# A recurrent scan on one core: eight steps' scaled keys written at once, and GpSimd's state-query product laid out with the row index innermost

## The chip, the cores and the metric

The kernel runs on one core of one Trainium2 chip. The metric is the time of the device for one execution, in microseconds (us); lower is better. TensorE is written PE (its weight loads PEld), VectorE DVE, ScalarE ACT, GpSimd POOL, SyncE SP. A span is the time from the first to the last instruction.

## What is computed

The block is a cross-attention, then a recurrent cell scanned over 32 time steps, then a mixture of eight experts, each added to the running `x`. The change touches the scan alone, which in the reference is:

```
S0 = zeros(batch, nb, n, n)            # batch 64, nb 4 blocks, n 32
def step(S, (logits_t, k_t, v_t, beta_t, q_t)):
    kn        = k_t / (norm(k_t) + 1e-06)
    retrieved = einsum('bnij,bnj->bni', S, kn)
    delta     = v_t - retrieved
    outer     = delta[..., :, None] * kn[..., None, :]
    S_upd     = tanh(beta_t[..., None] * S + outer)
    S_new     = (1 - w) * S + w * S_upd          # w from a top-2 router
    Sq        = einsum('bnij,bj->bni', S_new, q_t)
    out_t     = sum over blocks of sm * Sq * Sq * sigmoid(Sq)
```

## The kernel before

Every engine has its own program, written by hand, and the programs meet only at semaphores; there is no scheduler. Each of the 128 partitions holds one batch row and one pair of blocks, so that the state `S` is 128 partitions x 2 blocks (`g` = 0, 1) x 32 x 32 numbers, in two buffers that alternate with the step (`pos % 2`). The instructions of one step and one block have 1024 elements in a partition.

For step `t` and block `g` the work is:

- DVE `keys` (L1036) multiplies the raw keys of a step (both blocks, 64 numbers in SBUF, in `rowf`) by the inverse norms (`nrm3`, SBUF) into `bank0`, which lies in PSUM. It is called once a step, for the step after the present one, between the two halves of the step.
- DVE `state_keys` (L1048): `P1 = S * key`, waiting for the key (`knp_ok`) and for the state of that block (`st_ok`, raised by `blend`).
- PE `retrieve` (L446, L448) sums `P1` in PSUM; DVE `delta` (L1060) ends the sum, DVE `outer` (L1065) multiplies by the key into the pair of PSUM banks `pair[g]`, DVE `argument` (L1074) adds `A`.
- ACT `tanh` (L665), then DVE `blend` (L1055), which writes the new state and so releases the next `state_keys` of its block. ACT also scales the old state into `SP` (L670).
- POOL `beta_state` (L813) makes `A = S * beta`, POOL `query_state` (L822) makes `QP = S_new * query`. In `A` the second factor is constant along the innermost index. Both factors of both products are in SBUF. The order on POOL is A(t+1, 0), A(t+1, 1), QP(t, 0), QP(t, 1).
- ACT `beta_query` (L659, L660) copies the beta and the query of a step into `now`, after QP of two steps before has read that buffer (`qp_ok`); A(t+1, 0) waits for it.
- PE `readout` (L460) sums `QP` of two steps before into `bank3`, 16 times 128 columns; ACT `sq_out` (L653) copies that to `SQ2` (inside the tile `xcn`), and DVE adds its two halves after the scan (L1107).

The order of DVE in a step is this, and it is what the change edits:

```
state_keys(t, pos, 0)
blend(t - 1, pos - 1, 1)
keys(t + 1, pos + 1)
state_keys(t, pos, 1)
delta(t, 0); outer(t, pos, 0); argument(t, 0)
delta(t, 1); outer(t, pos, 1)
blend(t, pos, 0)
argument(t, 1)
```

Outside the scan, POOL's L754 (`qbd`) and L769 (`pv`) are products of 128 elements whose second factor is constant along the innermost index; the first factor of L754 is read with a stride of 64 elements (256 bytes), that of L769 is contiguous. DVE's L972 and L973 compare two views of `rowf`, and POOL's L796 squares a view of it: all in SBUF.

The order of ACT in a step is SP(g0), SP(g1), tanh(t, 0), beta_query(t + 1), sq_out(t - 2), tanh(t, 1).

Of the kernel before, what the change touches and what calls it, by code (L numbers as in the profile page):

```python
# [14 lines left out]
T = 32  # L15
# [11 lines left out]
N_ST = 32  # L27
BLK = 4
G2 = 2
# [27 lines left out]
def build(nc, xT, ctxT, cst_d, w1_d, w2_d, out_d, sorted_d):  # L57
    fp32, uint32 = mybir.dt.float32, mybir.dt.uint32
    ALU = mybir.AluOpType
# [3 lines left out]
    with ExitStack() as ctx:  # L63
        def sb(name, shape, dtype=fp32):
            return ctx.enter_context(nc.sbuf_tensor(name, shape, dtype))

        def sem(name):
            return ctx.enter_context(nc.semaphore(name))

        bank = [ctx.enter_context(nc.psum_tensor(f"bank{i}", [128, 512], fp32)) for i in range(4)]  # L70
# [9 lines left out]
        def C(name):  # L80
            return cst[:, COL[name][0]:COL[name][1]]

        x = sb("x", [D, TOK])
# [15 lines left out]
        rowf = sb("rowf", [128, T, ROWF])  # L99
# [9 lines left out]
        nrm3 = sb("nrm3", [128, T * G2])  # L109
# [15 lines left out]
        S = sb("S", [128, 2, G2, N_ST, N_ST])  # L125
# [3 lines left out]
        QP = sb("QP", [128, 2, G2, N_ST, N_ST])  # L129
        now = sb("now", [128, 2, 3, N_ST])  # L130
# [3 lines left out]
        SQ2 = xcn[:, :, :].rearrange("p k (t x) -> p k t x", t=T)  # L134
# [53 lines left out]
        knp_ok, p1_ok, pr_mm, dlt_ok, outer_ok, arg_ok, tanh_ok, st_ok = (  # L188
            sem(n) for n in ("knp_ok", "p1_ok", "pr_mm", "dlt_ok", "outer_ok", "arg_ok", "tanh_ok", "st_ok"))
        step_in = sem("step_in")  # L190
        bs_ok, qp_ok, sq_mm, sq_sb = (sem(n) for n in ("bs_ok", "qp_ok", "sq_mm", "sq_sb"))
# [82 lines left out]
        def _(pe):  # L274
# [178 lines left out]
            def readout(t, pos, half):  # L453

                if half == 0:
                    pe.wait_ge(qp_ok, 2 * t + 2)
                    if pos >= 1:
                        pe.wait_ge(sq_sb, t)
                for m in range(16 * half, 16 * half + 16, 2):
                    last = mm(bank[3][:, 0:4 * N_ST], C("ident"),  # L460
                              QP[:, pos % 2, :, :, m:m + 2].rearrange("p g i j -> p (g i) j"),
                              start=(m == 0), stop=(m == N_ST - 2))
                if half:
                    last.then_inc(sq_mm, 1)

            def step(t, pos):
                for g in range(G2):
                    retrieve(t, g)
                if pos >= 2:
                    for half in range(2):  # L470
                        readout(t - 2, pos - 2, half)
# [6 lines left out]
            for t in range(T - 2, T):  # L478
                for half in range(2):
                    readout(t, t, half)  # L480
# [92 lines left out]
        def _(act):  # L573
# [76 lines left out]

            def sq_out(t, pos):
                act.wait_ge(sq_mm, t + 1)
                nc.scalar.copy(SQ2[:, :, bass.ds(t, 1), :].rearrange("p k o x -> p (o x) k"),  # L653
                               bank[3][:, 0:4 * N_ST].rearrange("p (x k) -> p x k", k=2)).then_inc(sq_sb, 1)

            def beta_query(t, pos):
                if pos >= 2:
# [9 lines left out]
            def step(t, pos):  # L667
                for g in range(G2):
                    act.wait_ge(st_ok, 2 * t + g + 1)
                    af(SP[:, g, :, :], S[:, pos % 2, g, :, :], ACT.Copy,  # L670
                       scale=omw[:, bass.ds(t, 1), g])
                tanh(t, 0)
                if pos < T - 1:
                    beta_query(t + 1, pos + 1)
                if pos >= 2:
                    sq_out(t - 2, pos - 2)
                tanh(t, 1)
# [21 lines left out]

            sigmoid(0)  # L700
            sq_out(T - 2, T - 2)
            sigmoid(1)
            sigmoid(2)
            sq_out(T - 1, T - 1)
            summed_out(0)
            sigmoid(3)
# [38 lines left out]
        def _(pool):  # L745
# [71 lines left out]
            def query_state(t, pos):  # L817
                for g in range(G2):
                    pool.wait_ge(st_ok, 2 * t + g + 3)
                    if pos >= 2 and g == 0:  # L820
                        pool.wait_ge(sq_mm, t - 1)
                    pool.tensor_tensor(QP[:, pos % 2, g, :, :], S[:, (pos + 1) % 2, g, :, :],  # L822
                                       now[:, pos % 2, 2:3, :].to_broadcast([128, N_ST, N_ST]),
                                       ALU.mult).then_inc(qp_ok, 1)

            def step(t, pos):
                if pos < T - 1:
                    beta_state(t + 1, pos + 1)
                query_state(t, pos)
# [26 lines left out]
        def _(dve):  # L856
            v = nc.vector
# [174 lines left out]
            def flat(ap):  # L1032
                return ap.rearrange("p i j -> p (i j)")

            def keys(t, pos):
                v.tensor_tensor(bank[0][:, pos % 2 * 64:pos % 2 * 64 + 64].rearrange("p (g j) -> p g j", g=G2),  # L1036
                                rowf[:, bass.ds(t, 1), 0:64].rearrange("p o (g j) -> p (o g) j", g=G2),
                                nrm3[:, bass.ds(G2 * t, G2)].unsqueeze(2).to_broadcast([128, G2, N_ST]),
                                ALU.mult).then_inc(knp_ok, 1)

            def key_rows(pos, g):
                c = pos % 2 * 64 + g * N_ST
                return bank[0][:, c:c + N_ST].unsqueeze(1).to_broadcast([128, N_ST, N_ST])

            def state_keys(t, pos, g):
                dve.wait_ge(knp_ok, t + 1)
                dve.wait_ge(st_ok, 2 * t + g + 1)
                v.tensor_tensor(P1[:, g, :, :], S[:, pos % 2, g, :, :], key_rows(pos, g), ALU.mult).then_inc(p1_ok, 1)  # L1048

            def blend(t, pos, g):  # L1050
                n = 2 * t + g + 1


                dve.wait_ge(tanh_ok, n)
                v.scalar_tensor_tensor(flat(S[:, (pos + 1) % 2, g, :, :]), pair[g][:, :, :].rearrange("p a f -> p (a f)"),  # L1055
                                       wown[:, bass.ds(t, 1), g], flat(SP[:, g, :, :]), ALU.mult, ALU.add).then_inc(st_ok, 1)

            def delta(t, g):
                dve.wait_ge(pr_mm, 2 * t + g + 1)
                v.tensor_reduce(dlt[:, g, :], bank[1 + g][:, 0:4 * N_ST].rearrange("p (i m) -> p i m", m=4), AX.X,  # L1060
                                ALU.add).then_inc(dlt_ok, 1)

            def outer(t, pos, g):
                dve.wait_ge(dlt_ok, 2 * t + g + 1)
                v.tensor_tensor(pair[g][:, :, :].rearrange("p a (i j) -> p (a i) j", j=N_ST),  # L1065
                                dlt[:, g, :].unsqueeze(2).to_broadcast([128, N_ST, N_ST]), key_rows(pos, g),
                                ALU.mult).then_inc(outer_ok, 1)

            def argument(t, g):
                n = 2 * t + g + 1  # L1070
                dve.wait_ge(outer_ok, n)
                dve.wait_ge(bs_ok, n)
                psg = pair[g][:, :, :].rearrange("p a (i j) -> p (a i) j", j=N_ST)
                v.tensor_tensor(psg, psg, A[:, g, :, :], ALU.add).then_inc(arg_ok, 1)  # L1074

            def step(t, pos):
                state_keys(t, pos, 0)
                if pos >= 1:
                    blend(t - 1, pos - 1, 1)
                if pos < T - 1:  # L1080
                    keys(t + 1, pos + 1)
                state_keys(t, pos, 1)
                delta(t, 0)
                outer(t, pos, 0)
                argument(t, 0)
                delta(t, 1)
                outer(t, pos, 1)
                blend(t, pos, 0)
                argument(t, 1)

            keys(0, 0)
            for t in range(4):
                step(t, t)
            with dve.Fori(2, T // 2 - 1) as i:
                for u in range(2):
                    step(2 * i + u, 4 + u)
            for t in range(T - 2, T):
                step(t, t)
            blend(T - 1, T - 1, 1)


# [221 lines left out]
```

## Time and profile before

| what | value |
|---|---|
| median of 3 runs | 875.62 us (869.03 to 876.12) |
| the profiled execution | 875.36 us |
| its span | 873.2 us (2.16 us lie outside it) |
| mean granted clock of PE | 0.940 |
| the scan in it | 409.1 to 744.9 us, 335.8 us for 32 steps |
| busy share of the span, DVE, POOL, PE, ACT | 68%, 57%, 80%, 51% |

The scan is a little over a third of the span. Since the busy shares are means over three quite different stages, what counts for this change is read inside the scan. In the rows an operation stands as output `<-` inputs, the names of tiles without their numbers: `P` is `P1`, `bank` in L1036 is `bank0`, `pair` the banks of `outer` and `argument`, `rowf` the raw rows, `nrm` the inverse norms. A start is counted from the start of the span. A DVE row can start up to 0.1 us ahead of the end of the one in front of it.

### The profile page before, as it was taken

To read this page: it belongs to the slowest core of one execution; us is meant where nothing else is said; L and a number is where in the kernel's file an instruction comes from. 1 tells how busy PE (TensorE), PEld (TensorE's weight loads), DVE (VectorE), ACT (ScalarE), POOL (GpSimd) and SP (SyncE) were. 2 spreads that over 40 slices of the span, in tenths; PEclk is the share of its full clock that TensorE was granted. 3 is DMA by queue.
4 is the path that set the end of the run, shared out by engine and by line. 5 is a ranking of instruction groups with operands and counts; after the bars stand their busy time and mean duration, and the time that the engine had idled before them with its cause. 6 is when DMAs were issued, how large, how long until landed. Compare 5 with 4: busy or idle time off the path is not lost.

```text
span 873.2 us, 17864 instructions
## 1 busy us (share of the span) xinstructions
PE 696.9 (80%) x6147; PEld 571.4 (65%) x6147; DVE 590.6 (68%) x958; ACT 442.8 (51%) x1102; POOL 501.3 (57%) x384
## 2 busy tenths in 40 slices
PE   7798888888888888794587888877878888890697
PEld 4466666666666666463487777777777777690596
DVE  3345454444545444458999999999999999832375
ACT  2556666666666666243345444455444444330364
POOL 0345555555555555216578888888788888205344
PEclk9689999999999999997799999999999999966699
DMA  4001010100110016700000000000000000204331
GB/s 150 19 19 31 25 24 24 30 24 24 28 27 24 24 30 116 105 1 1 1 0 2 0 0 0 0 0 0 0 0 0 0 0 0 97 7 157 95 94 51
DMA packets 27045, 26.90 MB, mean 31 GB/s; under 512 B 5152, under 2 KB 25120, under 8 KB 26640
## 3 DMA queue, kind: packets, MB, share of 16 engines
q1 hardware_dynamic: 25520, 22.99, 10.7%
q0 software_dynamic: 1504, 3.62, 1.2%
q8 instruction: 13, 0.21, 0.1%
q14 instruction: 8, 0.07, 0.0%
HBM read 18.44 MB, written 8.17 MB: 30 GB/s over the span
## 4 chain that ended last, share of the span: by engine, by line
PE 41%; DVE 35%; issue 16%; ACT 3%; POOL 2%; DVEq 2%; DMA 1%; POOLq 0%; ACTq 0%; SPq 0%
DVE P L1048 8%; DVE pair L1065 8%; PE pair L346 7%; DVE pair L1074 7%; PE bank L357 7%; PE bank L325 5%; PE bank L373 5%; PE bank L333 2%; DVE S L1055 2%; POOL sorted_dram L846 2%; PE bank L446 2%; PE bank L376 2%; DVE dlt L1060 2%; ACT rowf L607 1%; PE bank L335 1%
## 5 line engine op out<-in xcount | busy, mean ns | idle before, releaser
L446 PE MATMUL bank<-P,cst 128*128 128x128 f32 x1024 | 151.7, 295 | 82.9 <-DVE P L1048 82.9
L760 POOL TENSOR_TENSOR rowf<-rowf,rinv 128x1028 f32<-128x1028 f32 x64 | 121.6, 1900 | 151.1 <-DVE rinv L901 151.1
L446 PEld LDWEIGHTS bank<-P,cst 128*128 128x128 f32 x1024 | 130.4, 200 | 94.8 <-DVE P L1048 94.8
L607 ACT ACTIVATE rowf<-pair,nmx 128x257 f32<-128x257 f32 x256 | 119.2, 471 | 98.0 <-DVE nmx L890 95.0
L813 POOL TENSOR_TENSOR A<-S,now 128x1024 f32<-128x1024 f32 x64 | 122.3, 1912 | 70.5 <-DVE S L1055 45.3
L822 POOL TENSOR_TENSOR QP<-S,now 128x1024 f32<-128x1024 f32 x64 | 150.4, 2371 | 1.3 <-PE bank L460 0.8
L890 DVE TENSOR_REDUCE nmx<-pair 128x2 f32<-128x514 f32 x128 | 88.3, 691 | 67.4 <-PE pair L346 67.4
L460 PE MATMUL bank<-QP,cst 128*128 128x128 f32 x1024 | 120.2, 273 | 2.0 <-POOL QP L822 1.4
L460 PEld LDWEIGHTS bank<-QP,cst 128*128 128x128 f32 x1024 | 117.3, 188 | 2.3 <-POOL QP L822 1.6
L665 ACT ACTIVATE pair<-pair 128x1024 f32<-128x1024 f32 x64 | 64.6, 1009 | 103.9 <-DVE pair L1074 100.9
L895 DVE COPY rowf<-bank 128x512 f32<-128x512 f32 x64 | 44.3, 692 | 105.5 <-PE bank L357 105.5
L346 PE MATMUL pair<-Ksb,qbd 32*128 32x257 f32 x512 | 91.7, 442 | 1.8 <-ACT Ksb L595 1.8
L1055 DVE SCALAR_TENSOR_TENSOR S<-pair,wown,SP 128x1024 f32<-128x1024 f32 x64 | 82.0, 1282 | 2.9 <-ACT pair L665 1.1
L357 PE MATMUL bank<-cst,rowf 128*128 128x128 f32 x512 | 82.0, 284 | 0.0
L670 ACT ACTIVATE SP<-S,omw 128x1024 f32<-128x1024 f32 x64 | 73.1, 1144 | 15.0 <-DVE S L1055 15.0
L1065 DVE TENSOR_TENSOR pair<-dlt,bank 128x1024 f32<-128x1024 f32 x64 | 78.7, 1229 | 2.2
L1074 DVE TENSOR_TENSOR pair<-pair,A 128x1024 f32<-128x1024 f32 x64 | 78.5, 1227 | 1.1
L357 PEld LDWEIGHTS bank<-cst,rowf 128*128 128x128 f32 x512 | 60.1, 143 | 28.5 <-issue 22.3
L1048 DVE TENSOR_TENSOR P<-S,bank 128x1024 f32<-128x1024 f32 x64 | 77.6, 1213 | 0.1
L373 PE MATMUL bank<-rowf,Vsb 128*32 128x128 f32 x1024 | 42.0, 281 | 41.5 <-issue 22.3
L373 PEld LDWEIGHTS bank<-rowf,Vsb 128*32 128x32 f32 x1024 | 26.3, 110 | 65.5 <-issue 63.6
L346 PEld LDWEIGHTS pair<-Ksb,qbd 32*128 32x128 f32 x512 | 38.9, 189 | 21.9 <-issue 10.8
(169 smaller groups left out, 1087.7 us busy)
## 6 DMA issues: line engine op xcount, KB each, us to landing
ctxr<-in_ctxT_dram SPq DMA_DIRECT2D x64, 129.0 KB, 2.1
sorted_in<-sorted_dram SPq DMA_DIRECT2D x23, 129.0 KB, 2.1
sorted_dram<-cst SPq DMA_DIRECT2D x2, 1472.0 KB, 16.2
S<-in_w_dram SPq DMA_DIRECT2D x1, 2048.0 KB, 7.9
xcn<-in_w_dram SPq DMA_DIRECT2D x1, 2048.0 KB, 7.9
out_dram<-cst SPq DMA_DIRECT2D x1, 1472.0 KB, 16.8
cst<-in_cst_dram SPq DMA_DIRECT2D x1, 1343.0 KB, 8.3
x<-in_xT_dram SPq DMA_DIRECT2D x4, 256.0 KB, 5.1
```

Source lines behind the costliest of these rows:

```text
L346: last = mm(bank[4 + g][:, 0:S_CTX], qbd[r, pos % 2, :, :], Ksb[r, pos % 2, :], start=True, stop=True)
L357: last = tr(bank[half][:, k * 128:(k + 1) * 128], P[:, pos % 4, 2 * half + g, c * KCH:(c + 1) * KCH], C("ident"))
L373: mm(heads(g), Vsb[:, pos % 4, c, 32 * g:32 * g + 32], PT[:, g // 2, g % 2, c, :], start=(c == 0), stop=False)
L446: last = mm(part, C("minus"), P1[:, g, :, m:m + 4], start=(m == 0), stop=(m == N_ST - 4))
L460: last = mm(bank[3][:, 0:4 * N_ST], C("ident"), QP[:, pos % 2, :, :, m:m + 2].rearrange("p g i j -> p (g i) j"), start=(m == 0), stop=(m = ...
L607: last = af(P[:, pos % 4, g, :], bank[4 + g][:, 0:S_CTX], ACT.Exp, bias=nmx[:, pos % 2, g:g + 1], accum_out=rsum[:, pos % 2, g:g + 1])
L760: pool.tensor_tensor(P[:, pos % 4, :, :], P[:, pos % 4, :, :], rinv[:, pos % 2, :].unsqueeze(2).to_broadcast([128, NG, S_CTX]), ALU.mult). ...
L813: pool.tensor_tensor(A[:, g, :, :], S[:, pos % 2, g, :, :], now[:, pos % 2, g, :].unsqueeze(2).to_broadcast([128, N_ST, N_ST]), ALU.mult). ...
L822: pool.tensor_tensor(QP[:, pos % 2, g, :, :], S[:, (pos + 1) % 2, g, :, :], now[:, pos % 2, 2:3, :].to_broadcast([128, N_ST, N_ST]), ALU.m ...
L1048: v.tensor_tensor(P1[:, g, :, :], S[:, pos % 2, g, :, :], key_rows(pos, g), ALU.mult).then_inc(p1_ok, 1)
L1065: v.tensor_tensor(pair[g][:, :, :].rearrange("p a (i j) -> p (a i) j", j=N_ST), dlt[:, g, :].unsqueeze(2).to_broadcast([128, N_ST, N_ST]), ...
L1074: v.tensor_tensor(psg, psg, A[:, g, :, :], ALU.add).then_inc(arg_ok, 1)
```

## The change

`keys` is called once for eight steps, at the start of the step whose number is a multiple of eight, ahead of `state_keys` of block 0. It has two instructions, one for each block, of 8 x 32 elements, and fills all of `bank0`. `key_rows` reads at `pos % 8` in place of `pos % 2`. DVE's loop holds eight steps in place of two (the first eight are written out). POOL's `QP` is stored as [j, i] (i, the row index, innermost): the state is read with a stride of 32 elements (128 bytes), and the query is constant along the innermost index. `readout` and `sq_out` read and write accordingly; what is computed stays the same.

```diff
 PE readout
-                              QP[:, pos % 2, :, :, m:m + 2].rearrange("p g i j -> p (g i) j"),
+                              QP[:, pos % 2, :, m:m + 2, :].rearrange("p g j i -> p g (j i)"),
 ACT sq_out
-                nc.scalar.copy(SQ2[:, :, bass.ds(t, 1), :].rearrange("p k o x -> p (o x) k"),
-                               bank[3][:, 0:4 * N_ST].rearrange("p (x k) -> p x k", k=2)).then_inc(sq_sb, 1)
+                nc.scalar.copy(SQ2[:, :, bass.ds(t, 1), :].rearrange("p k o (g i) -> p (o g) k i", g=G2),
+                               bank[3][:, 0:4 * N_ST].rearrange("p (g k i) -> p g k i", g=G2, k=2)).then_inc(sq_sb, 1)
 POOL query_state
-                    pool.tensor_tensor(QP[:, pos % 2, g, :, :], S[:, (pos + 1) % 2, g, :, :],
-                                       now[:, pos % 2, 2:3, :].to_broadcast([128, N_ST, N_ST]),
+                    pool.tensor_tensor(QP[:, pos % 2, g, :, :], S[:, (pos + 1) % 2, g, :, :].rearrange("p i j -> p j i"),
+                                       now[:, pos % 2, 2, :].unsqueeze(2).to_broadcast([128, N_ST, N_ST]),
                                        ALU.mult).then_inc(qp_ok, 1)
 DVE
-            def keys(t, pos):
-                v.tensor_tensor(bank[0][:, pos % 2 * 64:pos % 2 * 64 + 64].rearrange("p (g j) -> p g j", g=G2),
-                                rowf[:, bass.ds(t, 1), 0:64].rearrange("p o (g j) -> p (o g) j", g=G2),
-                                nrm3[:, bass.ds(G2 * t, G2)].unsqueeze(2).to_broadcast([128, G2, N_ST]),
-                                ALU.mult).then_inc(knp_ok, 1)
+            def keys(i):
+                for g in range(G2):
+                    v.tensor_tensor(bank[0][:, :].rearrange("p (t g j) -> p t g j", t=8, g=G2)[:, :, g, :],
+                                    rowf[:, bass.ds(8 * i, 8), g * N_ST:(g + 1) * N_ST],
+                                    nrm3[:, bass.ds(8 * G2 * i, 8 * G2)].rearrange("p (t g) -> p t g", g=G2)[:, :, g:g + 1]
+                                    .to_broadcast([128, 8, N_ST]), ALU.mult).then_inc(knp_ok, 1)
 
-            def state_keys(t, pos, g):
-                dve.wait_ge(knp_ok, t + 1)
+            def state_keys(t, pos, g, i):
+                dve.wait_ge(knp_ok, 2 * i + g + 1)
                 dve.wait_ge(st_ok, 2 * t + g + 1)
...
-            def step(t, pos):
-                state_keys(t, pos, 0)
+            def step(t, pos, i):
+                if pos % 8 == 0:
+                    keys(i)
+                state_keys(t, pos, 0, i)
                 if pos >= 1:
                     blend(t - 1, pos - 1, 1)
-                if pos < T - 1:
-                    keys(t + 1, pos + 1)
-                state_keys(t, pos, 1)
+                state_keys(t, pos, 1, i)
```

On DVE, in the loop, this is the passage from one step to the next in the kernel before (ISA and REGISTER_ALU are the sequencer's own work for addresses and waits; `P1` at S is `state_keys`, `S` at a pair is `blend`):

```order
L1074 TENSOR_TENSOR pair1<-pair1,A 128x1024 [waits bs_ok,outer_ok]
L1046 REGISTER_ALU
L1047 REGISTER_ALU [waits knp_ok]
L1048 TENSOR_TENSOR P1<-S,bank0 128x1024 [waits st_ok]
L1055 ISA [waits tanh_ok]
L1055 SCALAR_TENSOR_TENSOR S<-pair1,wown,SP 128x1024
L1036 ISA
L1036 TENSOR_TENSOR bank0<-rowf,nrm3 128x64
L1047 REGISTER_ALU [waits knp_ok]
L1048 TENSOR_TENSOR P1<-S,bank0 128x1024 [waits st_ok]
```

And the same passage now, inside the loop of eight steps:

```order
L1075 TENSOR_TENSOR pair1<-pair1,A 128x1024 [waits bs_ok,outer_ok]
L1048 ISA [waits knp_ok]
L1049 TENSOR_TENSOR P1<-S,bank0 128x1024 [waits st_ok]
L1056 ISA [waits tanh_ok]
L1056 SCALAR_TENSOR_TENSOR S<-pair1,wown,SP 128x1024
L1048 REGISTER_ALU [waits knp_ok]
L1049 TENSOR_TENSOR P1<-S,bank0 128x1024 [waits st_ok]
```

Nothing stands any more between `blend`, which raises `st_ok`, and the `state_keys` that waits for it.

On DVE, at the start of a step that is a multiple of eight (here the head of the loop), this stands now:

```order
L1056 SCALAR_TENSOR_TENSOR S<-pair0,wown,SP 128x1024 [waits tanh_ok]
L1075 TENSOR_TENSOR pair1<-pair1,A 128x1024 [waits bs_ok,outer_ok]
L1094 UNCONDITIONAL_BRANCH
L1094 ISA
L1037 ISA
L1037 TENSOR_TENSOR bank0<-rowf,nrm3 128x8x32
L1037 ISA
L1037 TENSOR_TENSOR bank0<-rowf,nrm3 128x8x32
L1047 ISA
L1048 ISA [waits knp_ok]
L1049 TENSOR_TENSOR P1<-S,bank0 128x1024 [waits st_ok]
```

The two key instructions have moved from behind a `blend` to between the `argument` of block 1 and the `state_keys` of block 0. The orders of POOL, PE and ACT are what they were.

## Rows read from the trace of the kernel before

**Rows 1.** The chain of waits by line, inside one step, 599.1 to 609.5 us.
```profile
by line: issue 31.4%; DVE pair L1074 23.6%; DVE P L1048 22.5%; DVE pair L1065 20.7%; DVE dlt L1060 4.0%; DVE S L1055 2.9%; DVE bank L1036 2.2%; DVEq L1047 0.8%; DVEq L1055 0.3%; DVEq L1072 0.2%
```

**Rows 2.** Timeline of DVE, one step: start us, us, operation.
```profile
599.18 1.21 DVE L1048 TENSOR_TENSOR P<-S,bank 128x1024 f32<-128x1024 f32 x1
600.47 1.28 DVE L1055 SCALAR_TENSOR_TENSOR S<-pair,wown,SP 128x1024 f32<-128x1024 f32 x1
601.67 0.22 DVE L1036 TENSOR_TENSOR bank<-rowf,nrm 128x64 f32 x1
601.81 1.22 DVE L1048 TENSOR_TENSOR P<-S,bank 128x1024 f32<-128x1024 f32 x1
...
603.26 1.23 DVE L1065 TENSOR_TENSOR pair<-dlt,bank 128x1024 f32<-128x1024 f32 x1
604.52 1.23 DVE L1074 TENSOR_TENSOR pair<-pair,A 128x1024 f32<-128x1024 f32 x1
...
607.12 1.28 DVE L1055 SCALAR_TENSOR_TENSOR S<-pair,wown,SP 128x1024 f32<-128x1024 f32 x1
608.31 1.22 DVE L1074 TENSOR_TENSOR pair<-pair,A 128x1024 f32<-128x1024 f32 x1
609.44 1.21 DVE L1048 TENSOR_TENSOR P<-S,bank 128x1024 f32<-128x1024 f32 x1
```

**Rows 3.** Timeline of POOL in the same step; in brackets the idle time before.
```profile
601.84 1.91 POOL L813 TENSOR_TENSOR A<-S,now 128x1024 f32<-128x1024 f32 x1 [1.05 <-DVE S L1055]
603.71 4.68 POOL L822 TENSOR_TENSOR QP<-S,now 128x1024 f32<-128x1024 f32 x2
609.11 1.91 POOL L813 TENSOR_TENSOR A<-S,now 128x1024 f32<-128x1024 f32 x1 [0.72 <-ACT now L660]
```

**Rows 4.** Timeline of ACT at the end of that step.
```profile
608.51 0.24 ACT L659 COPY now<-BT 128x64 f32 x1 [1.72 <-POOL QP L822]
608.66 0.21 ACT L660 COPY now<-rowf 128x32 f32 x1
609.08 0.39 ACT L653 COPY xcn<-bank 128x128 f32 x1 [0.20 <-PE bank L460]
609.57 1.01 ACT L665 ACTIVATE pair<-pair 128x1024 f32<-128x1024 f32 x1
```

**Rows 5.** POOL's costliest groups, whole span: busy us, mean ns, idle before.
```profile
L822 POOL TENSOR_TENSOR QP<-S,now 128x1024 f32<-128x1024 f32 x64 | 150.4, 2371 | 1.3 <-PE bank L460 0.8 <-DVE S L1055 0.5
L813 POOL TENSOR_TENSOR A<-S,now 128x1024 f32<-128x1024 f32 x64 | 122.3, 1912 | 70.5 <-DVE S L1055 45.3 <-ACT now L660 25.2
...
L754 POOL TENSOR_TENSOR qbd<-qT,cst 128x128 f32<-128x128 f32 x64 | 29.8, 466 | 23.6 <-DVE qT L885 20.6 <-PE pair L346 2.6
L769 POOL TENSOR_TENSOR pv<-Vsb,rowf 128x128 f32<-128x128 f32 x64 | 26.0, 406 | 6.1 <-POOL rowf L760 2.2
```

**Rows 6.** Timeline of POOL and DVE ahead of the scan.
```profile
397.03 0.29 DVE L972 TENSOR_TENSOR cmpa<-rowf 128x128 f32<-128x128 f32 x1
397.07 1.14 POOL L796 TENSOR_TENSOR KN<-rowf 128x512 f32<-128x512 f32 x1 [0.47 <-DVE rowf L956]
397.24 1.13 DVE L973 TENSOR_TENSOR cmpb<-rowf 128x128 f32<-128x128 f32 x1
```

**Rows 7.** Timeline of POOL and DVE at the first step of the scan.
```profile
409.11 0.23 DVE L1036 TENSOR_TENSOR bank<-rowf,nrm 128x64 f32<-128x64 f32 x1
409.37 1.22 DVE L1048 TENSOR_TENSOR P<-S,bank 128x1024 f32<-128x1024 f32 x1
409.73 3.78 POOL L813 TENSOR_TENSOR A<-S,now 128x1024 f32<-128x1024 f32 x2 [5.13 <-ACT now L660]
410.51 1.22 DVE L1036 TENSOR_TENSOR bank<-rowf,nrm 128x64 f32<-128x64 f32 x1
```

**Rows 8.** DVE groups, forms kept apart, for the length of a product with two SBUF inputs.
```profile
L1113 DVE TENSOR_TENSOR KN<-P 128x512 f32<-128x512 f32 x4 | 2.7, 682 | 0.0
...
L1157 DVE TENSOR_TENSOR eeq<-eeq,cst 128x128 f32<-128x128 f32 x1 | 0.3, 293 | 0.0
```

More of the change, by code:

```diff
@@ L1033, in flat @@
                 return ap.rearrange("p i j -> p (i j)")
-            def keys(t, pos):
-                v.tensor_tensor(bank[0][:, pos % 2 * 64:pos % 2 * 64 + 64].rearrange("p (g j) -> p g j", g=G2),
-                                rowf[:, bass.ds(t, 1), 0:64].rearrange("p o (g j) -> p (o g) j", g=G2),
-                                nrm3[:, bass.ds(G2 * t, G2)].unsqueeze(2).to_broadcast([128, G2, N_ST]),
-                                ALU.mult).then_inc(knp_ok, 1)
+            def keys(i):
[4 more added lines that the diff above has]
+                                    .to_broadcast([128, 8, N_ST]), ALU.mult).then_inc(knp_ok, 1)
             def key_rows(pos, g):
-                c = pos % 2 * 64 + g * N_ST
+                c = pos % 8 * 64 + g * N_ST
                 return bank[0][:, c:c + N_ST].unsqueeze(1).to_broadcast([128, N_ST, N_ST])
-            def state_keys(t, pos, g):
-                dve.wait_ge(knp_ok, t + 1)
+            def state_keys(t, pos, g, i):
+                dve.wait_ge(knp_ok, 2 * i + g + 1)
                 dve.wait_ge(st_ok, 2 * t + g + 1)
@@ L1089, in step @@
                 argument(t, 1)
[L1091 to L1098, printed above, removed]
+            for t in range(8):
+                step(t, t, 0)
+            with dve.Fori(1, T // 8) as i:
+                for u in range(8):
+                    step(8 * i + u, 8 + u, i)
             blend(T - 1, T - 1, 1)
```

## The prediction

> **What bounds the kernel now.** I first asked the chain of waits what the scan waits for, inside one step [rows 1]. Everything on it is DVE: its four kinds of 1024-element instruction, `delta`, `keys`, and "issue", which here is the part of an instruction that the chain gives to no event while DVE is at work. So the step is as long as DVE's row of instructions. The timeline of DVE shows that row without a hole: from one `state_keys` of block 0 to the next it is 609.44 - 599.18 = 10.26 us [rows 2]. The change can then act in two ways: it can shorten or lengthen DVE's row, or make another engine so late that DVE waits for it.
>
> How late the others are comes from the timelines of POOL and ACT. QP ends at 603.71 + 4.68 = 608.39; `now` is copied at 608.51 and 608.66; `sq_out` could then start at about 608.83, but waits for PE until 609.08; `tanh` of block 1 starts at 609.57, behind the `argument` that ends at 608.31 + 1.22 = 609.53 [rows 2 to 4]. ACT is in order, so a later QP pushes `now`, `sq_out` and that `tanh`. From the start of `sq_out` (0.39 us long) to the next ACT start I leave 0.25 us, as 0.15 us pass from the first copy (0.24 us long) to the second: QP's pair may end 609.57 - 0.25 - 608.83 = 0.5 us later before DVE feels it. In the other direction nothing is gained: POOL stands idle 1.05 us for `blend` and 0.72 us for `now` [rows 3].
>
> **The per-step key product taken out.** It is 0.22 us long [rows 2], but that is not what its removal is worth. Behind it stands `state_keys` of block 1, which needs the state that the `blend` in front of it writes. That `blend` ends at 600.47 + 1.28 = 601.75, and `state_keys` starts at 601.81, 0.06 us later. `keys` ran in the shadow of the wait for `blend`. What remains without it is the shortest step from an instruction to one that needs its result: `outer` ends at 603.26 + 1.23 = 604.49 and `argument` starts at 604.52, so 0.03 us. The gain is 0.03 us in each of some 28 steps (in the first three DVE waits for PE anyway), together -0.7 us, about as 0.02 to 0.03 can be read. If the wait were not there it would be 0.14 us a step (601.67 to 601.81), which is a rival below.
>
> **The two products of eight steps put in.** Steps 0, 8, 16 and 24 get two instructions of 256 elements ahead of `state_keys` of block 0. The nearest rows with two inputs in SBUF are 293 ns for 128 and 682 ns for 512 elements [rows 8], so 0.42 us for 256, and 0.33 us from start to start, since a DVE row starts 0.09 us ahead of the end of the one before. Undisturbed, the two put 0.66 us into DVE's row.
>
> They will not be undisturbed. The old `keys` ran at 601.67 to 601.89, and POOL was idle until 601.84 [rows 2, 3]: it sat in POOL's gap. The new ones start at about 609.44, when A(t, 0) has been running since 609.11 and runs until 611.02 [rows 2, 3]. What a DVE instruction with both inputs in SBUF does when a POOL product already runs is in the trace twice. The second `keys` of the scan, at 410.51, lies under an A that started at 409.73 and lasts 1.91 us, to 411.64: it takes 1.22 us in place of 0.22 and ends at 411.73, 0.09 us after A [rows 3, 7]. And L973, at 397.24 under the product of 397.07 to 398.21, takes 1.13 us and ends at 398.37, 0.16 us after it, while its twin L972, which started 0.04 us ahead of that product, takes 0.29 us [rows 6]. So DVE is held to the end of POOL's instruction, and then does its elements: 0.09 us for 64, 0.16 for 128, by the same line 0.3 us for 256. This is what the Trainium skill's "SBUF — State Buffer" states in "SBUF: two separate sides": a DVE instruction with two SBUF inputs and a POOL instruction that reads SBUF share a port pair, whoever starts first has it for the whole instruction. By that rule and by the rows the sum is the same; without it the term would be 0.66 us a time.
>
> So the first key product ends at 611.02 + 0.3 = 611.3, the second starts at 611.25 and runs free, since POOL then waits for a `blend` that stands behind it in DVE's row; `state_keys` starts at 611.6 in place of 609.44, 2.15 us later. Something comes back: today `blend` starts 1.29 us after `state_keys` of block 0 because its `tanh` ends only at 610.58, while an unhindered follower starts 1.13 to 1.19 us after (607.12 to 608.31, 608.31 to 609.44) [rows 2]; by then the `tanh` will be long done, which gives back 0.1 to 0.15. **2.0 us, three times (steps 8, 16, 24): +6.1 us.** The bounds are 0.5 (not held) and 2.5 us (A starts late and both are caught).
>
> At step 0 the first product starts at 409.11 and the second at 409.44, ahead of A at 409.73 [rows 7], as L972 was ahead of L796, so I take them as free: two of 0.33 and a dependent start against the one that gave `state_keys` at 409.37, **+0.4 us**; if the second is caught, `state_keys` starts at 411.6 and it is +2.3 us. The held `keys` at 410.51 vanishes, but it hid under PE's sums for block 0, for which DVE waited after it in any case, so it gives nothing back.
>
> **POOL's product with the row index innermost.** Two things change. The query becomes constant along the innermost index, as the factor in A is: A takes 1912 ns, QP 2371 for the same 1024 elements [rows 5]. And the state is read with a stride of 128 bytes. For that the nearest rows are L754 and L769, 128 elements each, second factor constant along the innermost index, the first strided in L754 and contiguous in L769: 466 against 406 ns, 0.47 ns an element [rows 5]. On A that is 1912 + 480 = **about 2.39 us, the same as now**: the gain of one is the loss of the other. Bounds: 1.91 us if the stride is free, and 1.5 times A's, 2.87 us. With 2.39 nothing moves on the path. A(t, 0) starts 0.04 us later and the held key product ends as much later, which is lost in the rounding.
>
> The Trainium skill, "GPSIMD Engine Reference", "Performance pitfalls for Q7 kernels", speaks against the edit: it states that an SBUF read with a step above 8 bytes costs 50% more an element. The trace's 466 against 406 ns says 15%, on short instructions. What 50% would do is the second rival.
>
> **Layout of `readout` and `sq_out`.** The matmuls of `readout` have the same number and size; `sq_out` has 0.1 us to spare behind PE [rows 4] and keeps its 128 elements. Nothing.
>
> **Sum.** -0.7 + 6.1 + 0.4 + 0 = +5.8 us. On the profiled 875.4 us this is 881.2 us; that execution is 0.26 us below the median of the three shown, so **881.4 us**, 0.7% slower. A measurement of this kernel can tell about 1% from no change, so this would read as no change.
>
> **Rivals.**
>
> First, not slower: `keys` frees its whole 0.14 us in the step. For it speaks that DVE's row is the path; against it, that the follower waits for the `blend`. It gives 31 x -0.14 = -4.3, and with free key products 3 x 0.5 + 0.4 = +1.9: 873.2 us. It decides if `state_keys` starts ahead of the end of `blend`. Chance 5%.
>
> Second, slower by over 1%: the strided product takes POOL past its slack. The loop is `blend` of block 1, A(t+1, 1), QP twice, `now`, `sq_out`, `tanh` of block 1, `blend`. It has 0.5 us to spare, so it decides from QP = 2.37 + 0.25 = 2.62 us. At 2.87 us the pair is 1.0 us longer, 0.5 us a step over the slack, 29 times 0.5 = +14.5; a held key product then costs perhaps 1 us, since DVE has slack. 875.6 + 14.5 + 3 = 893 us. For it stands the skill's figure above (1.5 times A's 1912 ns is what I priced, worked out as an estimate), against it the 0.47 ns an element. Chance 17%, of which half lies between 884 and 893.
>
> Third, less held: QP is as short as A, 1.91 us. Then POOL's A(t, 0) begins 0.9 us earlier, ends at 610.1, and the held product ends at 610.4: 1.1 us a time, 3.3 + 0.4 - 0.7 = +3.0, 878.6 us; or the key products are not held at all, 3 x 0.5 + 0.4 - 0.7 = +1.2, 876.8 us. Chance together 17%.
>
> Fourth, more held: step 0 is caught too and each batch costs 2.5 us: 7.5 + 2.3 - 0.7 = +9.1, 884.7 us. Chance 8%.
>
> **How the numbers follow.** The forecast has 53%, between 879 and 884. Slower by over 1% (above 884.4) is the second rival, half the fourth, and little of the forecast's own edge: 25%. Faster by over 1% (below 866.9) needs the first rival and more: 3%. The rest, 72%, is within 1%. The range leaves out the first rival's far side and the worst of the second: 873 to 892.
>
> **What would show it.** In the changed kernel: DVE's step at 10.23 us outside the batches, `state_keys` of block 1 starting 0.03 us behind `blend`; the first of each pair of L1037 rows near 1.9 us long and ending with A, the second near 0.4; QP near 2.4 us and POOL's idle times as now. I am wrong if QP is above 2.6 us and ACT's `tanh` starts late, or if the L1037 rows are short.

## The result and the profile after

The changed kernel took 886.21 us (median of 6 runs, 878.0 to 889.49) against 875.85 us (6 runs, 869.03 to 876.49): 1.0127 times as long, 95% interval 1.0071 to 1.0182. It is 10.4 us slower; 5.8 us had been forecast.

The profiled execution is the fastest of the six, 878.0 us with a span of 875.8 us, only 2.6 us more than the span before (873.2). Its scan is longer by much more than that, while the stages outside, in which nothing was changed, happen to be shorter: 404.9 against 409.1 us ahead of the scan, and 133.4 against 139.7 us from the last full step to the end. So the scan is compared by itself. The measure used from here on is **the 30 steps**: from the start of the first to the start of the last `blend` of block 1 that stands behind a `state_keys`. Before it is 422.66 to 733.52, 310.9 us; after 419.21 to 742.41, 323.2 us, 12.3 us more.

In the timeline of DVE after, inside the loop, a step without a batch is 10.22 or 10.23 us long (10.24 to 10.26 before). Three have a batch, and their rows answer to those of one step in [rows 2]. The timeline of DVE at step 8, up to the first key product:

```profile
493.40 1.22 DVE L1075 TENSOR_TENSOR pair<-pair,A 128x1024 f32<-128x1024 f32 x1
494.53 2.10 DVE L1037 TENSOR_TENSOR bank<-rowf,nrm 128x256 f32 x1
```

The same timeline further on, with both key products in one row:

```profile
494.53 2.43 DVE L1037 TENSOR_TENSOR bank<-rowf,nrm 128x256 f32 x2
496.88 1.21 DVE L1049 TENSOR_TENSOR P<-S,bank 128x1024 f32<-128x1024 f32 x1
498.01 1.27 DVE L1056 SCALAR_TENSOR_TENSOR S<-pair,wown,SP 128x1024 f32<-128x1024 f32 x1
499.31 1.22 DVE L1049 TENSOR_TENSOR P<-S,bank 128x1024 f32<-128x1024 f32 x1
501.95 0.29 DVE L1061 TENSOR_REDUCE dlt<-bank 128x32 f32<-128x128 f32 x1 [1.42 <-PE bank L446]
```

The timeline of POOL there, which answers to [rows 3]:

```profile
491.19 2.51 POOL L822 TENSOR_TENSOR QP<-S,now 128x1024 f32<-128x1024 f32 x1
494.43 1.91 POOL L813 TENSOR_TENSOR A<-S,now 128x1024 f32<-128x1024 f32 x1 [0.73 <-ACT now L660]
```

And the timeline of PE, with the idle time before in brackets:

```profile
498.14 0.49 PE L446 MATMUL bank<-P,cst 128*128 128x128 f32 x2 [4.13 <-DVE P L1049]
498.46 0.31 PE L448 MATMUL bank<-rowf,cst 128*128 x2
498.61 3.66 PE L446 MATMUL bank<-P,cst 128*128 128x128 f32 x16
502.10 0.31 PE L448 MATMUL bank<-rowf,cst 128*128 x2
502.24 1.81 PE L446 MATMUL bank<-P,cst 128*128 128x128 f32 x14
```

The first key product starts at 494.53, 0.10 us behind A, and takes 2.10 us: A ends at 496.34, the product at 496.63. The second, up to 496.96, takes 0.42. Then comes what was not forecast: PE, idle for 4.13 us, needs 3.66 us for 16 matmuls (14 of block 0 and the first 2 of block 1; the granted clock is 0.51 from 498.61 to 502.10), where the next 14 take 1.81 us as in an ordinary step, and DVE waits 1.42 us for it in `delta`. The windows of the batch step, of the step behind it and of the one after show PE's granted clock in the third column from the right (1.00 is the higher of its two levels, 2.4 GHz, 0.50 the lower, 1.2 GHz).

```profile
485.50:498.01 12.51, 8.12 (x68) 7.74 (x68) 12.30 (x14) 5.81 (x8) 9.38 (x5) 1.00 0.00 0
498.01:509.73 11.72, 9.49 (x69) 9.30 (x69) 10.11 (x11) 3.93 (x7) 8.71 (x4) 0.85 0.00 0
509.73:519.96 10.23, 8.12 (x69) 7.74 (x69) 10.03 (x11) 4.75 (x8) 8.14 (x4) 1.00 0.00 0
```

The three batch steps take 12.51, 12.49 and 12.50 us (+2.27 each), the three behind them 11.72, 11.86 and 11.79 (+1.56 on average). One early step at 11.52 us (+1.3), also at a low clock, has no batch near it. 6.8 + 4.7 + 1.3 = 12.8, less 0.5 for the shorter ordinary steps, is the 12.3 us. POOL's groups answer to [rows 5]: QP is 2502 ns long (2371 before), A as before.

```profile
L813 POOL TENSOR_TENSOR A<-S,now 128x1024 f32<-128x1024 f32 x64 | 122.4, 1914 | 75.6 <-DVE S L1056 53.4
L822 POOL TENSOR_TENSOR QP<-S,now 128x1024 f32<-128x1024 f32 x64 | 158.8, 2502 | 0.8 <-PE bank L460 0.4
```

### The profile page after: what moved, and what is told of

It reads as the page before. It is cut to its first block, busy times and chain, and to the rows that moved or that the text cites. A ratio compares the mean times of both kernels' runs of the same rounds, so it can differ in the third digit from the quotient of the medians.

```text
span 875.8 us, 17769 instructions
## 1 busy us (share of the span) xinstructions
PE 690.3 (79%) x6147; PEld 567.3 (65%) x6147; DVE 595.5 (68%) x934; ACT 437.6 (50%) x1102; POOL 509.8 (58%) x384
## 4 chain that ended last, share of the span: by engine, by line
PE 41%; DVE 39%; issue 12%; ACT 3%; POOL 2%; DVEq 2%; DMA 1%; POOLq 0%; ACTq 0%; SPq 0%
DVE pair L1075 8%; DVE P L1049 8%; DVE pair L1066 7%; PE pair L346 7%; PE bank L357 7%; DVE S L1056 5%; PE bank L325 5%; PE bank L373 5%; PE bank L446 4%; PE bank L333 2%; POOL sorted_dram L846 2%; PE bank L376 2%; DVE dlt L1061 2%; ACT rowf L607 1%; DVE avm L908 1%
## 5 line engine op out<-in xcount | busy, mean ns | idle before, releaser
L446 PE MATMUL bank<-P,cst 128*128 128x128 f32 x1024 | 157.5, 304 | 90.4 <-DVE P L1049 90.4
L446 PEld LDWEIGHTS bank<-P,cst 128*128 128x128 f32 x1024 | 136.8, 208 | 101.4 <-DVE P L1049 101.4
L813 POOL TENSOR_TENSOR A<-S,now 128x1024 f32<-128x1024 f32 x64 | 122.4, 1914 | 75.6 <-DVE S L1056 53.4
L822 POOL TENSOR_TENSOR QP<-S,now 128x1024 f32<-128x1024 f32 x64 | 158.8, 2502 | 0.8 <-PE bank L460 0.4
```

The lines of the kernel that those rows point to most:

```text
L446: last = mm(part, C("minus"), P1[:, g, :, m:m + 4], start=(m == 0), stop=(m == N_ST - 4))
L813: pool.tensor_tensor(A[:, g, :, :], S[:, pos % 2, g, :, :], now[:, pos % 2, g, :].unsqueeze(2).to_broadcast([128, N_ST, N_ST]), ALU.mult). ...
```

## The experiments

The theory after the result: DVE's key products, with two inputs in SBUF, are held by POOL's A; the hold leaves PE idle, PE's clock falls, and the step behind pays again. The rivals: the strided QP reaches DVE through POOL's loop; the batches are slow for their shape or for the loop's head; the slow step behind has another cause than PE's idle time. "Idle products" are matmuls whose results nobody uses.

| run | 30 steps, us | median, us | ratio to before, 95% interval |
|---|---|---|---|
| before (its profile) | 310.9 | | |
| changed | 323.2 | 886.21 | 1.0127 (1.0071 to 1.0182) |
| keys alone | 321.5 | 884.96 | 1.0104 (1.0031 to 1.0177) |
| QP alone | 312.2 | 874.68 | 0.9976 (0.9928 to 1.0025) |
| norms in PSUM | 315.6 | 873.05 | 0.9995 (0.9973 to 1.0018) |
| PE busy at the batches | 321.2 | 883.12 | 1.0099 (1.0056 to 1.0143) |
| batches of four | 336.9 | 898.82 | 1.0288 (1.0245 to 1.0331) |
| QP later by a memset | 326.5 | 884.26 | 1.0128 (1.008 to 1.0177) |
| before, 24 idle products ahead | 310.9 | 874.19 | 1.0012 (0.9979 to 1.0045) |
| before, 24 ahead and 5 a step | 310.8 | 874.64 | 0.9994 (0.994 to 1.0048) |
| changed, PE busy in every step | 316.7 | 877.51 | 1.0028 (1.0001 to 1.0054) |
| before, PE busy from the start | 307.2 | 865.98 | 0.9898 (0.985 to 0.9947) |
| norms in PSUM, PE busy from the start | 308.7 | 865.07 | 0.9897 (0.9837 to 0.9956) |

### One half of the change at a time

**Keys alone.** From the changed kernel, QP, `readout` and `sq_out` put back:

```diff
-                    pool.tensor_tensor(QP[:, pos % 2, g, :, :], S[:, (pos + 1) % 2, g, :, :].rearrange("p i j -> p j i"),
-                                       now[:, pos % 2, 2, :].unsqueeze(2).to_broadcast([128, N_ST, N_ST]),
+                    pool.tensor_tensor(QP[:, pos % 2, g, :, :], S[:, (pos + 1) % 2, g, :, :],
+                                       now[:, pos % 2, 2:3, :].to_broadcast([128, N_ST, N_ST]),
```

> The changed kernel with its eight-step key products, but GpSimd's QP, the readout and the copy behind it in their old layout. What is read is the distance from the first to the last blend of block 1 that stands behind a state_keys (30 steps): 310.9 us before, 323.2 us changed. If all the loss comes from the key products (held by a running GpSimd product, and the slower PE step that follows), it is 323 us again and the time is 9 to 11 us above before. If the strided QP has a part in it, the distance falls below 320 us. QP back at 2.37 us.

321.5 us and a ratio of 1.0104: most of the loss comes from the keys. But the batch steps are 12.22 or 12.23 us here against 12.50, so QP's layout has a part in it after all. The first batch step and the start of its pair of products:

```profile
494.34 1.22 DVE L1075 TENSOR_TENSOR pair<-pair,A 128x1024 f32<-128x1024 f32 x1
495.47 2.15 DVE L1037 TENSOR_TENSOR bank<-rowf,nrm 128x256 f32 x2
497.54 1.21 DVE L1049 TENSOR_TENSOR P<-S,bank 128x1024 f32<-128x1024 f32 x1
```

The pair takes 2.15 us in place of 2.43, since A had started at 495.09, 0.38 us ahead of the first product, and not 0.10. A QP pair that ends 0.26 us later starts A 0.26 us later and holds the keys as much longer. The expectation's "below 320" was not met, so this part is small: 3 x 0.27 us.

**QP alone.** The same edit the other way on the kernel before.

> The kernel before with only QP's layout (and readout and sq_out) changed. QP was 2.50 us in the changed kernel, 0.13 us longer each, 0.25 us a pair; GpSimd's loop was taken to have 0.5 us of slack. Theory: 30 steps take 310.9 us as before, the time is that of before within its noise. Rival (strided QP reaches DVE): more than 0.1 us a step, 314 us or more.

QP takes 2500 ns; every steady step stays at 10.24 to 10.26 us. The 312.2 us hold one slow step (11.64 us, at a low clock). The change of layout alone costs nothing that can be measured.

### What holds the key products

**Norms in PSUM.** From the changed kernel:

```diff
-            v.reciprocal(nrm3[:, :], nrm3[:, :]).then_inc(link_ok, 1)
+            v.reciprocal(bank[3][:, 128:192], nrm3[:, :]).then_inc(link_ok, 1)
...
-                                    nrm3[:, bass.ds(8 * G2 * i, 8 * G2)].rearrange("p (t g) -> p t g", g=G2)[:, :, g:g + 1]
+                                    bank[3][:, bass.ds(128 + 8 * G2 * i, 8 * G2)].rearrange("p (t g) -> p t g", g=G2)[:, :, g:g + 1]
...
                 if pos % 8 == 0:
+                    if pos >= 8:
+                        dve.wait_ge(sq_sb, t - 2)
                     keys(i)
```

> The changed kernel with the inverse norms written into an unused part of bank3 in PSUM, so that the key products have one SBUF input in place of two (with a wait for sq_out of three steps before, which is over by then). Theory of the shared port: the first key product of a batch takes 0.42 us in place of 2.16, a batch step takes 10.23 + 0.5 to 0.66 us in place of 12.5, PE is idle some 2.3 us in place of 4.1 and keeps its clock, so the step behind takes 10.23 us in place of 11.8: 30 steps in 311 to 314 us. Rival (the product is long for its shape, its addresses or the loop's head, not for a second SBUF input): still 2 us long, 323 us.

```profile
577.67 1.22 DVE L1075 TENSOR_TENSOR pair<-pair,A 128x1024 f32<-128x1024 f32 x1
578.94 0.76 DVE L1037 TENSOR_TENSOR bank<-rowf,bank 128x256 f32 x2
579.61 1.21 DVE L1049 TENSOR_TENSOR P<-S,bank 128x1024 f32<-128x1024 f32 x1
```

Same place, same 2 x 256 elements, same POOL product running (A started at 578.75), but one SBUF input: the pair takes 0.76 us in place of 2.43. Two of the batch steps are 10.90 us (+0.68). The third, 12.24, and two others fell on slow stretches of PE's clock, which is why the 30 steps were 315.6 and not at most 314. One of the two others (11.15 us) stands right behind a batch in which PE had waited only 2.59 us, so a shorter wait made the slow step behind a batch rarer, one in three, and did not end it. The shape and the loop's head are ruled out, and the whole kernel is level with before (0.9995).

**Batches of four.** `keys` for 4 steps, 128 elements an instruction, called where `pos % 4 == 0`, twice in a loop of eight steps:

```diff
-                                    rowf[:, bass.ds(8 * i, 8), g * N_ST:(g + 1) * N_ST],
+                                    rowf[:, bass.ds(4 * i, 4), g * N_ST:(g + 1) * N_ST],
...
-                if pos % 8 == 0:
+                if pos % 4 == 0:
```

> The changed kernel with key products for four steps at once, two of 128 elements each, so seven batches inside the scan in place of three, of half the elements. Theory of the held product: what counts is the wait for the end of A, not the elements: a batch step takes 10.23 + 2.0 us (0.3 less than with 256 elements), seven times 14 us, and with the slower PE steps behind them (1.0 to 1.6 us each) 30 steps take 325 to 332 us. Rival (cost by elements): half as much seven times, 320 us or less without slow PE steps.

The six batch steps in the loop are 12.26 or 12.27 us, +2.04, with half the elements: what is paid is the wait for the end of A, once per batch. With the steps behind them (11.14 to 12.61 us) the 30 steps came out at 336.9 us, above the expected 325 to 332: the slow steps of PE were again put too low.

### PE's clock

**PE busy at the batches.** From the changed kernel, with PE's loop unrolled to eight steps:

```diff
             def step(t, pos):
+                if pos == 8:
+                    pe.wait_ge(dlt_ok, 2 * t - 1)
+                    for k in range(15):
+                        mm(bank[1][:, 128:256], C("ident"), C("mean"), start=True, stop=True)
                 for g in range(G2):
                     retrieve(t, g)
```

> The changed kernel with PE's loop written for eight steps and, at the steps 8, 16 and 24, 15 idle products of 128 columns (results unused) ahead of the sums of block 0, in the time in which PE otherwise waits 4.1 us for the held key products. The key products stay held: the batch step stays at 12.5 us. If the slow step behind it (11.8 us, granted clock 0.85) comes from PE's idle time, it falls back to 10.23 us with clock 1.00: 30 steps in 318 to 319 us. If it comes from something else in the batch (late QP, late A), it stays at 11.8 us and 323 us.

Windows of step 16, and of the two behind it:

```profile
569.40:581.89 12.49, 11.47 (x98) 11.09 (x98) 12.35 (x12) 5.66 (x8) 9.33 (x5) 1.00 0.00 0
581.89:592.12 10.23, 8.13 (x69) 7.76 (x69) 10.03 (x12) 3.88 (x7) 8.16 (x4) 1.00 0.00 0
592.12:603.21 11.09, 9.57 (x68) 9.27 (x68) 10.22 (x10) 4.83 (x8) 9.29 (x5) 0.85 0.00 0
```

PE's wait in the first batch step is 0.76 us in place of 4.13, and the step behind each batch is cured (10.22 or 10.23 us, clock 1.00), as expected. But four other steps are slow at a low clock: one ahead of the first batch (11.64 us) and three that are two, four and two steps behind a batch (11.09, 11.36, 11.26; the expectation of the next run puts them one to three steps later, which is not exact). So 321.2 us remain in place of the expected 318 to 319. That left open whether the clock is a matter of PE's idle time at all.

**Changed, PE busy in every step.** The same, 15 idle products at the batch steps and 5 at every other step.

> The changed kernel with idle products on PE in every step: 15 at the steps 8, 16 and 24, 5 at each other one. With 15 at the batch steps alone (the run e4) the slow stretches of PE's clock left the step behind the batch but came one to three steps later. If they come from PE's idle time in general, they are gone now: 30 steps take 30 x 10.225 + 3 x 2.27 + 5 for the cold first steps = 318 us (e4 321.2, changed 323.2), with every step outside the batches and the first three at 10.2 us. If they come whatever PE does, 3 or 4 slow steps are seen again, 321 us or more.

```profile
481.59:494.09 12.50, 11.47 (x98) 11.09 (x98) 12.29 (x14) 5.82 (x8) 9.36 (x5) 1.00 0.00 0
494.09:504.31 10.22, 9.24 (x79) 8.86 (x79) 10.02 (x11) 3.87 (x7) 8.15 (x4) 1.00 0.01 2
```

No slow step is left but the first two; the batch steps are still 12.50. The 30 steps take 316.7 us, 318 expected, and the kernel is 0.3% above before in place of 1.3%. So the hold itself costs about 3 x 2.27 us, and the rest of the loss was PE's clock, which goes with its idle time.

**Before, with idle products.** 24 of them ahead of the scan; and the same with 5 in every step from 1 on:

```diff
+            for k in range(24):
+                mm(bank[1][:, 128:256], C("ident"), C("mean"), start=True, stop=True)
             for t in range(4):
                 step(t, t)
```

> The kernel before, with 24 idle products on PE (results unused) in the 11 us in which PE waits ahead of the scan's first sums. If PE's low clock at the start of the scan comes from that idle time, the first steps (11.9 to 12.1 us before, granted clock 0.71 in that stretch) come down towards 10.25 us and the time falls by 4 to 6 us. If the clock rises late whatever PE does, the steps stay at 12 us. It also is a second look at the scan of before: no or one slow stretch of PE's clock in its steady steps is expected, against four in the changed kernel.

> The kernel before, with the 24 idle products ahead of the scan and 5 more (1.2 us) in each step ahead of the sums of block 0, where PE otherwise waits 1.8 us. If short slow stretches of PE's clock come from PE's idle time in a step, there is none in the steady steps and every step takes 10.25 us; if they come whatever PE does, some are seen. The time is 4 to 6 us under before if the first steps are also cured. Cost if the products stand in the way in a slow stretch: up to 1.2 us a step there.

Neither moved the time, and the first two full steps stayed at 11.7 to 12.2 us. The 24 products ran at the high clock in 5.62 us, PE then idled for 5.67 us, to 409.21, and its clock was 0.51 from 408 to 411 us. In the timeline of PE with the 24 alone, these are the starts of the scan and of its first full step:

```profile
409.21 0.80 PE L446 MATMUL bank<-P,cst 128*128 128x128 f32 x2 [5.67 <-DVE P L1050]
421.28 0.80 PE L446 MATMUL bank<-P,cst 128*128 128x128 f32 x2 [5.09 <-DVE P L1050]
```

PE's waits were thus left: 5.67 us ahead of the scan in both runs, and in the first two full steps 5.09 and 5.80 us (as in before) with the 24 alone, 3.97 and 4.66 us with 5 products a step. Neither run has a slow stretch in its steady steps; nor has before. In before PE's longest wait in a steady step is 1.8 us, and 5 idle products a step have nothing to cure there.

**Before, PE busy from the start; and the same on norms in PSUM.** 46 idle products ahead of the scan, 15 in the steps 1 and 2, 5 in each later one (8 at the batch steps of the second kernel).

> The kernel before with 46 idle products ahead of the scan (24 ran at the high clock and left 5.7 us of idle time in the run e5, and the clock fell), 15 in the steps 1 and 2 and 5 in each later step. If the low clock of the first steps comes from PE's idle time, they fall from 12 towards 10.25 us and step 0 shortens too: 4 to 7 us less in all, 867 to 870 us. If the clock rises late whatever PE does, no change.

> Both together on the changed kernel: inverse norms in PSUM (key products not held), and PE at work from before the scan on. 3 batch steps at 10.9 us, all other steps at 10.2 us: 30 steps in 308 to 309 us. If the first steps are cured, 5 to 8 us less than before in all, within 1 us of the run e10, since the batch costs 0.67 us three times and saves 0.02 us a step.

The windows of before, for the start of its scan and its first two full steps:

```profile
409.10:422.66 13.56, 7.02 (x36) 6.83 (x36) 11.38 (x13) 4.77 (x9) 5.70 (x3) 0.63 0.00 0
422.66:434.59 11.93, 6.12 (x36) 5.93 (x36) 10.19 (x13) 4.49 (x7) 8.44 (x4) 0.79 0.00 1
434.59:446.70 12.11, 10.54 (x68) 10.35 (x68) 10.25 (x13) 4.78 (x8) 8.44 (x4) 0.76 0.01 1
```

The windows of the first two full steps in the first of these kernels:

```profile
420.72:430.92 10.20, 7.90 (x66) 7.52 (x66) 10.10 (x13) 4.58 (x7) 8.36 (x4) 1.00 0.01 2
430.92:441.11 10.19, 9.25 (x78) 8.87 (x78) 10.09 (x12) 4.96 (x8) 8.20 (x5) 1.00 0.00 0
```

The timeline of PE in it, at the same two places:

```profile
410.73 0.49 PE L446 MATMUL bank<-P,cst 128*128 128x128 f32 x2 [0.76 <-DVE P L1054]
420.82 0.49 PE L446 MATMUL bank<-P,cst 128*128 128x128 f32 x2 [2.21 <-DVE P L1054]
```

The first full steps fall from 12 to 10.2 us, and both kernels beat before: 0.9898 and 0.9897, 8 to 9 us, more than the 4 to 7 and 5 to 8 us expected. Of that the scan shows 2.0 us ahead of its first full step (409.46 to 420.72 against 409.37 to 422.66) and 3.7 us in the 30 steps of the first kernel, 5.7 us in all; where the rest of its 8.3 us between the medians arises was not traced. With the hold gone, the batches of eight are neither a gain nor a loss: 308.7 against 307.2 us for the 30 steps, and the same time.

### How much later QP may end

**QP later by a memset.** On the kernel before:

```diff
                                       ALU.mult).then_inc(qp_ok, 1)
+                    if g == 0:
+                        pool.memset(idle[:, pos % 2, :], 0.0)
```

> The kernel before with a memset of 1024 elements on GpSimd between the two QP products (a write of a scratch tile), some 0.9 to 1.0 us, so that QP's pair ends that much later. The slack of GpSimd's loop was put at 0.5 us a step: a step takes 10.25 + 0.4 to 0.5 us, 30 steps 323 to 326 us against 310.9. If the slack is larger than 1 us, nothing changes; if there is none, 30 steps take 338 us or more.

The memset takes 952 ns. The timeline of POOL in a step:

```profile
547.18 2.36 POOL L823 TENSOR_TENSOR QP<-S,now 128x1024 f32<-128x1024 f32 x1
549.48 0.95 POOL L827 MEMSET idle<- 128x1024 f32 x1
550.39 2.36 POOL L823 TENSOR_TENSOR QP<-S,now 128x1024 f32<-128x1024 f32 x1
```

The timeline of ACT at the end of that step:

```profile
552.87 0.24 ACT L660 COPY now<-BT 128x64 f32 x1 [2.61 <-POOL QP L823]
553.02 0.21 ACT L661 COPY now<-rowf 128x32 f32 x1
553.18 0.38 ACT L654 COPY xcn<-bank 128x128 f32 x1
553.35 1.12 ACT L666 ACTIVATE pair<-pair 128x1024 f32<-128x1024 f32 x1
```

The timeline of DVE behind it, in the next step:

```profile
554.61 1.28 DVE L1058 SCALAR_TENSOR_TENSOR S<-pair,wown,SP 128x1024 f32<-128x1024 f32 x1 [0.49 <-ACT pair L666]
```

A steady step takes 10.65 to 10.67 us, 0.41 more than before, and the chain is the one of the prediction: QP, `now`, `sq_out`, `tanh`, `blend`. From the start of the first QP to the end of the second it is now 5.57 us (547.18 to 552.75) against 4.68 before [rows 3]: 0.89 us added, 0.41 of it felt, so the slack is 0.48 us; 0.5 had been read from the rows. Two steps at a low clock (12.6 us each), and two more at 10.84 and 10.87, bring the 30 steps to 326.5 us.

## Why the prediction was right, and where it was short

**Right: the removed key product is worth 0.02 to 0.03 us, not 0.14.** Steps without a batch went from 10.25 to 10.225 us. The wait of `state_keys` for the `blend` in front of it is what remained, 0.03 us in the loop (498.01 + 1.27 to 499.31).

**Right: the batch is held by A.** The first product ends 0.29 us after A, 0.3 had been forecast for 256 elements; the second runs free. With keys alone the first product takes 1.82 to 1.89 us, as the "near 1.9" of the prediction; with the changed QP it is 2.10 to 2.16. The run with keys alone gives +2.0 us a batch step, the forecast term. With the changed QP it is +2.27, since A starts later. By the Trainium skill's rule in "SBUF — State Buffer", "SBUF: two separate sides", it is a DVE instruction with two SBUF inputs that waits for a running GpSimd instruction; the run with the norms in PSUM agrees, 0.76 against 2.43 us.

**Right: +0.4 us at step 0.** The two products start at 404.94 and `state_keys` at 405.61, 0.67 us later against 0.26 before. They were ahead of A and were not held.

**Mis-sized: QP at "about 2.39 us, the same as now".** It is 2.50 us. From L754 against L769 [rows 5] I had taken 0.47 ns for a strided element; it is 2502 - 1914 = 588 ns for 1024, 0.57 ns. The pair stays inside the slack of 0.5 us, so the step does not see it, but "lost in the rounding" was wrong for the batches: 0.27 us three times, 0.8 us. The 50% of the Trainium skill's "GPSIMD Engine Reference", "Performance pitfalls for Q7 kernels", did not come: the same product with a strided input takes 31% more (2502 against 1914 ns), and the measurement decides.

**Missing: what the hold does to PE.** I followed the hold as far as DVE's own row and wrote that something comes back at `blend`. I did not ask what PE does meanwhile. In an ordinary step it waits 1.8 us for `state_keys` of block 0, and the hold makes that 4.13 us; the trace of before had shown the price: PE is idle for 11.22 us ahead of the scan and for 5.09 and 5.80 us in the first two full steps, its clock is 0.63, 0.79 and 0.76 in the first three windows, and these full steps take 11.9 and 12.1 us in place of 10.25. I had set these steps aside as "DVE waits for PE anyway". The term is 3 x 1.56 = 4.7 us, and with it and QP's 0.8 the sum would have been 5.8 + 5.5 = +11.3 us against the measured +10.4.

So the time, 886.2 us, lies in the range, but not where the forecast's sum had it, and the likelier reading, "within 1%", did not hold: the measured 1.27% is the case to which I gave 25%, and it came by neither the second nor the fourth rival. That the range holds is luck in part: its upper end was there for the second rival, which did not happen, and nothing in it stood for PE.

**The rivals.** The first (the full 0.14 us is freed) is ruled out by the ordinary steps. The second did not happen, but its loop and its slack are right, as the memset shows. Of the third, a free stride is ruled out by QP's 2.50 us, and key products that are not held by the 2.10 us of the first one. Of the fourth, step 0 is ruled out; its longer hold came to 2.27 us, not 2.5.

**Open.** PE's clock also fell in steady steps where no batch stood in front: once each in the changed kernel, with keys alone, with QP alone and with batches of four, twice with the norms in PSUM (one of the two in the slow batch step, 10 us ahead of its key products), four times where only the batch steps were filled, and four times with the memset. It fell in no steady step of the four runs in which every step was filled, but neither in the profile of before and in the run with 24 idle products ahead alone. What in an ordinary step tips it was not found, and each count is from one profiled execution. Idle products shorten PE's waits and add to its work at the same time; which of the two keeps the clock up, these runs do not separate.

## What to carry to other kernels

Before moving a VectorE instruction with two SBUF inputs, look at what GpSimd does at its new place. In a gap of GpSimd it costs its own length, or nothing in the shadow of a wait; under a GpSimd product it costs the rest of that product. One input in PSUM removes the hold. When a stall is priced, follow it to TensorE as well: the idle time may come back as a low clock in the next step, and idle products that fill TensorE's waits can be worth more than the edit under study.

## What the runs showed of the hardware

- A product of 2 x 256 elements on VectorE under a running GpSimd product: 2.43 us with two SBUF inputs, 0.76 us with one input in PSUM.
- A held product ends 0.09, 0.16 and 0.29 us after GpSimd's instruction for 64, 128 and 256 elements [rows 6, 7].
- A GpSimd product of 1024 elements: 1.91 us with one factor constant along the innermost index, 2.37 us with a factor that repeats by rows, 2.50 us with a constant factor and the other read with a stride of 128 bytes.
- PE's granted clock was 0.51 over the 3 us around the end of a wait of 5.67 us (408 to 411 us, the wait ends at 409.21), and 0.85 over the step behind 4.13 us without work; it stayed at 1.00 in every full step of the runs in which idle products filled PE from the start of the scan. In the changed kernel, with keys alone and with batches of four it fell in or right behind PE's wait of 3.8 to 4.2 us at each of 13 batches; at none of the 6 batches at which 15 idle products had cut that wait to 0.8 us.
- Of the same kind of PE matmul (`P1` summed), 16 take 3.66 us at the low clock and 14 take 1.81 us at the high one.
- A near tie in the recorded starts does not tell who was first: behind the scan of the changed kernel a DVE product of 512 elements with two SBUF inputs is recorded at 753.74, 0.16 us ahead of the last QP (753.90), and takes 2.97 us in place of 0.68.
